# High and low feature parts summed in the same 128 PSUM columns instead of side by side in 256

## The diff under test

The matmul of 256 columns becomes two of 128 columns with the same mask block: the first takes the high part, the second the low part, and both add into the same 128 PSUM columns. The two branches now lie in columns 0 to 255 of the bank. The copies out take 128 columns per branch, and the two additions of the halves are gone. GpSimd's other work in `features` stays, with `mu` as its scratch.

```diff
             def features(s):
                 pu, mu = t1[:, :, 0:F], t1[:, :, F:2 * F]
-                nc.gpsimd.tensor_tensor(pu, pu, mu, ALU.add)
-                pool.drain()
...
-                    nc.scalar.activation(t1[:, t, :], acc[t][:, 0:2 * F], ACT.Copy,
+                    nc.scalar.activation(t1[:, t, 0:F], acc[t][:, 0:F], ACT.Copy,
                                          scale=weights(s, t)).then_inc(evac_done, 1)
...
-                    nc.vector.scalar_tensor_tensor(t1[:, t, :], acc[t][:, 2 * F:4 * F], weights(s, t),
-                                                   t1[:, t, :], ALU.mult, ALU.add).then_inc(acc_free, 1)
+                    nc.vector.scalar_tensor_tensor(t1[:, t, 0:F], acc[t][:, F:2 * F], weights(s, t),
+                        t1[:, t, 0:F], ALU.mult, ALU.add).then_inc(acc_free, 1)
...
-                nc.vector.tensor_tensor(t1[:, :, 0:F], t1[:, :, 0:F], t1[:, :, F:2 * F], ALU.add)
...
-                            mm = nc.tensor.matmul(acc[t][:, g * 2 * F:(g + 1) * 2 * F], lhs, v[:, g, ds(jt + q, 1), :],
-                                                  start=lead and g == 0, stop=False, skip_group_check=True)
+                            for k in range(2):
+                                mm = nc.tensor.matmul(acc[t][:, g * F:(g + 1) * F], lhs,
+                                                      v[:, g, ds(jt + q, 1), k * F:(k + 1) * F],
+                                                      start=lead and g + k == 0, stop=False, skip_group_check=True)
```

## The program it belongs to

```python
e   = leaky_relu(feat_1 + feat_2.T, 0.2)              # 4096 x 4096
U   = softmax(where(adj > 0, e, -9e15), axis=1)
prop_u = U @ x                                        # first pass
rowsum = sum(U * 0.5 * U, axis=1)
feat = soft_threshold(coe[2] * (prop_u - x * rowsum) + (1 - coe[2]) * (x + prop_u - x * rowsum))
pu = U @ feat                                         # second pass
out = mix(feat, pu, rowsum, h0, coe)
x = x + out
x = x + experts(layernorm(x))                         # two of eight experts per row
```

## Baseline

| what | before |
|---|---|
| median of three runs (lowest, highest) | 924.63 us (922.33, 925.42) |
| span of the profiled execution | 924.2 us |
| TensorE busy, first pass, 100 to 400 us (three stretches of 100) | 284.51 of 300 us |
| TensorE busy, second pass, 500 to 860 us | 354.7 of 360 us |
| VectorE busy, the same two stretches | 278.55 and 251.84 us |
| matmul of high and low parts (L1014), 128x256 | x4096, 550.2 us, mean 273 ns |
| ScalarE copy of branch 0 (L470), 128x256 | x64, median 474 ns |
| VectorE addition of branch 1 (L690), 128x256 | x64, median 474 to 476 ns |
| VectorE operation of 128x128 from PSUM, for size (L900) | x256, mean 344 ns |
| GpSimd addition of the halves (L387), 128x512 | x8, median 1276 ns |
| VectorE addition of the halves (L807), 128x512 | x8, median 684 ns |

### Profiler output for the unedited kernel

How to read it: one execution, slowest core, us unless ns; L and a number is a source line. 1 busy time by engine, 2 the same in 40 slices (tenths; PEclk the granted TensorE clock), 3 DMA queues, 4 the chain that set the end, 5 groups by cost and what they waited for, 6 DMA issues and landing times.

```text
span 924.2 us, 27523 instructions
## 1 busy us (share of the span) xinstructions
PE 835.7 (90%) x8931; PEld 715.0 (77%) x8931; DVE 731.0 (79%) x1942; ACT 664.6 (72%) x921; POOL 197.9 (21%) x339
## 2 busy tenths in 40 slices
PE   1658899999999999998698999999999999999978
PEld 1647788888888888887576788888888888788846
DVE  7579999999999999998989676685867758577653
ACT  3378878787878787877677668677676877768543
POOL 2086151515151515151610101001010010101000
PEclk9679999999999999999999999999999999999979
DMA  6144566666666666654020101001010010100000
GB/s 183 60 148 139 186 203 199 203 198 201 201 197 203 194 204 193 195 160 127 24 75 6 36 2 46 1 11 34 11 34 0 11 34 11 34 0 24 22 12 12
DMA packets 58214, 88.60 MB, mean 96 GB/s; under 512 B 2712, under 2 KB 21696, under 8 KB 58176
## 3 DMA queue, kind: packets, MB, share of 16 engines
q1 hardware_dynamic: 56048, 81.82, 28.2%
q0 software_dynamic: 2128, 6.31, 2.3%
HBM read 83.91 MB, written 4.21 MB: 95 GB/s over the span
## 4 chain that ended last, share of the span: by engine, by line
PE 73%; DVE 14%; issue 4%; DVEq 3%; ACT 3%; DMA 1%; POOLq 1%; POOL 1%; SPq 0%; ACTq 0%
PE bank L1014 43%; PE bank L1111 12%; PE bank L1099 7%; PE bank L998 5%; DVE ring L681 3%; DVE v L659 2%; DVE edges L670 2%; DVE identb L880 1%; PE bank L987 1%; PE bank L1018 1%; PE bank L1081 1%; ACT ring L459 1%; DMA edges<-in_x 1%; PE bank L980 1%; DVEq L658 1%
## 5 line engine op out<-in xcount | busy, mean ns | idle before, releaser
L1014 PE MATMUL bank<-v,ring 128*128 128x256 f16 (+1 forms) x4096 | 550.2, 273 | 40.3 <-DVE ring L681 20.3
L459 ACT ACTIVATE ring<-edges,kpow 128x512 bf16 (+1 forms) x512 | 399.4, 809 | 114.4 <-PE bank L1018 39.2
L1014 PEld LDWEIGHTS bank<-v,ring 128*128 128x128 bf16 x4096 | 396.2, 98 | 107.9 <-issue 43.2
L1018 PE MATMUL bank<-sq,ring 128*128 (+1 forms) x2048 | 284.6, 167 | 0.0
L681 DVE TENSOR_SCALAR ring<-edges,kpow 128x512 bf16 (+1 forms) x512 | 249.4, 533 | 15.1 <-PE bank L1014 8.2
L670 DVE SCALAR_TENSOR_TENSOR edges<-thr,f,bank 128x512 f32 (+1 forms) x256 | 177.8, 740 | 22.9 <-PE bank L998 22.4
L1018 PEld LDWEIGHTS bank<-sq,ring 128*128 128x128 bf16 x2048 | 192.2, 96 | 3.6
L900 DVE SCALAR_TENSOR_TENSOR x<-bank,identb,x 128x128 f32<-128x128 f32 x256 | 72.0, 344 | 75.2 <-PE bank L1111 74.7
L1099 PE MATMUL bank<-z,stage 128*128 128x512 f16 x384 | 95.4, 385 | 0.9 <-DVE z L798 0.4
L451 ACT ACTIVATE nat<-stage 128x1536 bf16<-128x1536 f32 x64 | 94.1, 1470 | 0.9 <-DVEq L645 0.9
L998 PE MATMUL bank<-identb,nat 128*128 128x128 bf16 x1024 | 78.7, 220 | 13.5 <-POOLq L325 13.5
(11 more groups left out here) (184 smaller groups left out, 644.7 us busy)
## 6 DMA issues: line engine op xcount, KB each, us to landing
stage<-in_adj SPq DMA_DIRECT2D x64, 1024.0 KB, 5.5
edges<-in_x SPq DMA_DIRECT2D x4, 512.0 KB, 6.0
thr<-thr_dram SPq DMA_DIRECT2D x8, 256.0 KB, 5.5
xs<-in_x SPq DMA_DIRECT2D x8, 256.0 KB, 5.6
feat_dram<-xs SPq DMA_DIRECT2D x8, 256.0 KB, 4.7
xs<-in_x POOLq DMA_DIRECT2D x8, 256.0 KB, 3.3
nat<-in_L_gnn_h POOLq DMA_DIRECT2D x8, 256.0 KB, 4.0
nat<-feat_dram POOLq DMA_DIRECT2D x8, 256.0 KB, 3.8
```

Source lines behind the costliest of these rows:

```text
L459: nc.scalar.activation(ring[:, 0, (2 * p + q) % 4, :], edges[:, ds((jt + q) * N + s * W, W)], ACT.Relu, bias=kpow[:, 1, ds(jt + q, 1)], sc ...
L1014: mm = nc.tensor.matmul(acc[t][:, g * 2 * F:(g + 1) * 2 * F], lhs, v[:, g, ds(jt + q, 1), :], start=lead and g == 0, stop=False, skip_grou ...
L1018: mm = nc.tensor.matmul(sqb[:, o:o + 6], lhs, sq[:, ds(jt + q, 1), g, :], start=lead and g == 0 and t == 0, stop=False, skip_group_check=True)
```

## On the chip

Slower: a run takes 0.67% more time than it did.

The changed kernel takes 931.1 us (median of four, 929.61 to 931.87) against 924.83 us (922.33 to 925.42): ratio 1.0067, 95% interval 1.0051 to 1.0084. It is slower by 6.3 us.

The account below looks back on a forecast made before the run. TensorE, 90% busy, was taken to bound the kernel where the change acts. Added matmuls cost 8 us and savings return 7, so +1 us: 925.5 us predicted, range 918 to 936, no change likeliest (0.36).

Parts of the forecast that it names:

- 7 us back at the seams: Savings where engines wait on each other: 4.5 us from shorter copies, 1.3 us from the GpSimd addition, 1.2 us at the end.
- the price is only the fixed part of a matmul, about 2 ns: Both passes on TensorE: 4096 more matmuls, same columns in all, cost 8 us (2.5 to 15.6), nearly all on the path.
- loads stay hidden: TensorE: the 4096 added weight loads should stay hidden, as eight 128-column transposes with own blocks take 55 ns each.
- The rival: TensorE: adding into just-written columns waits, or a load shows; at 10 ns each about 959 us; slower in all 0.35.
- The copies: ScalarE and VectorE empty 128 columns per row tile, 0.35 us instead of 0.47; 4.5 us off TensorE's 9.8 us of waits.
- The GpSimd addition: Into the second pass: the 1.28 us addition leaves the chain where VectorE sets the pace, saving 1.3 us.
- the other additions run beside TensorE and save nothing: Additions other than those credited in the transition and at the end: run beside TensorE, saving nothing.
- The 1.2 us at the end: Kernel end: the shorter combine and the missing 0.68 us addition together save 1.2 us.

## Afterwards

### Why the prediction was right in its range and wrong in its middle

The forecast was 925.5 us, 918 to 936, with no change the likeliest: 8 us for the added matmuls, 7 us back at the seams. The measured 931.1 us lies in the range, but the kernel became slower by 0.7%, because the price of the split was taken at half its size. That the range held is in part luck: 15.8 us is at the far end of the 2.5 to 15.6 us that the forecast allowed for the added matmuls, but that end was worked out from a larger fixed part and not from what happened, and savings that were put too low made up for some of it. With the split alone, halves still side by side and every copy and addition as before, the kernel takes 940.5 us, 15.8 us more than before; summing both halves in the same columns, with the shorter copies and without the two additions, then gives back 9.4 us. That the split costs more than they return is the cause of the outcome.

- **The step "the price is only the fixed part of a matmul, about 2 ns" failed.** The fixed part itself was well placed: the forecast bracketed it between 0.6 and 3.8 ns, and a superblock of the second pass went from 56.17 to 56.86 us for 256 added matmuls, 2.7 ns each, 5.5 us over eight superblocks. The Trainium skill, "TensorE: Matmul & The Clock Gate", section "Back-to-back issue gap", gives columns / 2.4 + 2.5 ns as the distance of isolated matmuls at the full clock; the trace agrees, with 56, 109 and 215 ns for 128, 256 and 512 columns at a granted clock of 1.00. The same section states about 81 ns at 128 columns in a stream with loads; here such a stream, each matmul with its load, runs at 56 ns, and the measurement decides.
- **What was missed is the first pass.** There the split costs 1.65 us per superblock where the fixed part gives 0.69. In the loop over column tiles each distinct address of the moving operand has a register operation, 736 for these matmuls after and 368 before, and at the head of a pair, behind a wait, matmuls with one ahead of them start 124 ns apart: 256 columns (108 ns) cover most of that, 128 (55 ns) do not. Such late starts sum to 0.61 us per superblock before and 2.30 us with the split alone, and the distances between starts behind feature matmuls grew by 2.12 us in all. Not all of it is time lost, since TensorE's waits for its masks shrink in turn, here by 0.71 us: with one of three loop steps written out, the late starts of the changed kernel fall by 1.26 us and its superblock by 0.36 us. In the kernel before, the loop written out whole, which leaves no such register operation, takes 4.5 us off. That they cost time is so shown; that they are the whole remaining 0.96 us per superblock (1.65 - 0.69) isn't, because with its loop written out the changed kernel stops 33 us for instructions.
- **That loads stay hidden was right.** A second load behind each 256-column matmul, with no second matmul, leaves the time at 923.98 us, ratio 0.9994 (0.9979 to 1.0010) to the kernel before. Behind 128 columns a load alone was not tried; there each matmul with its load goes by in 56 ns.
- **The rival, that a matmul waits for sums just written to its columns, did not happen.** Side by side or in the same columns, a superblock of the second pass takes 56.86 us.
- **The savings were taken too low, 7 us against 9.4.** The copies were put at 4.5 us, taken off TensorE's 9.8 us of waits for VectorE's copies; those waits fell to 6.5 us, and the copies with VectorE's missing addition give 5.8 us. The GpSimd addition was put at 1.3 us, once, in the transition to the second pass, since "the other additions run beside TensorE and save nothing". Put back into the changed kernel it costs 3.65 us: 2.1 in the transition, and 0.3 in each first-pass superblock. The step that failed took it as a piece of the chain there: in the transition the chain of the kernel before has no GpSimd operation at all. The addition slows VectorE, which is 93% busy in the first pass and sets the pace in the transition: one 128x128 operation of VectorE took 1.29 us beside GpSimd's and 0.28 us after them. The Trainium skill, "SBUF — State Buffer", section "Who interferes with whom", says that VectorE in its two-port modes contends with GpSimd for a pair of ports that the two share, and that the first to issue holds it for its whole instruction. These rows agree as far as they go: VectorE's operation started 0.05 us after one of GpSimd's, and ended 0.07 us after it.
- **The 1.2 us at the end failed.** From the last combine to the transposes of the last rows 18.37 us went by before and 18.23 after: VectorE waits there for the expert matmuls, and its shorter work only waits longer.

### What to carry to other kernels

Before one matmul is cut into two, count what each instruction brings besides its columns: the fixed 2.7 ns in a steady stream, and in a loop the register operations of its addresses (starts 124 ns apart behind a wait), which a matmul of 55 ns no longer covers. Price an operation on a side engine by what it slows beside it, not only by whether it is on the chain. An experiment that writes a loop out has to be looked at for stops at the fetch of instructions before its time is used.

### What the runs showed of the hardware that was not expected

- In the first pass, at the head of a pair behind a wait, a matmul with a register operation ahead of it mostly starts 124 ns after the one before, with 6, 128 or 256 columns alike.
- With the loop inside each first-pass superblock written out, the changed kernel stops TensorE for 33.0 us in all: six stops of 5.2 to 6.1 us, one behind each jump back of the loop over superblocks, with 1.43 MB of instructions moved in the execution. The kernel before, written out the same way but with a third fewer feature and 6-column matmuls, moves 0.38 MB and has no such stop.
- Matmuls that add into the columns of the matmul just ahead of them cost no more than those that don't: 56.86 us per superblock of the second pass either way.
